# A graph network's edge products: float32 in place of six bfloat16 parts, with the mask in PSUM

**Profiler page.** One profiled execution on the slowest core, in us unless ns is written; L12 is line 12 of the kernel. 1 busy time (PEld: TensorE's weight loads), 2 busy tenths in 40 slices (PEclk: granted clock), 3 DMA queues, 4 the chain that ended last, 5 costly groups with the idle time before them and its releaser, 6 DMA issues. The chain is left out here.

```text
span 6955.8 us, 211275 instructions
## 1 busy us (share of the span) xinstructions
PE 4039.9 (58%) x94692; PEld 3831.8 (55%) x94692; DVE 3898.4 (56%) x3998; ACT 1722.0 (25%) x2121; POOL 5205.2 (75%) x4713
## 2 busy tenths in 40 slices
PE   3666666565544466666656544446666666654445
PEld 2666666565444466666656544446666665554444
DVE  6666665565444466666555544446666665554444
ACT  2222222222111222222222212122222222221112
POOL 3887887777777487878777777747778777777774
PEclk6777777776666677777777666567777777775666
DMA  2111111111111111111111111111111111111111
GB/s 57 25 24 24 25 24 27 28 28 28 24 24 24 42 24 24 25 24 24 28 27 29 27 25 24 24 42 25 24 24 24 25 27 28 27 27 25 24 25 38
DMA packets 228220, 190.95 MB, mean 27 GB/s; under 512 B 118915, under 2 KB 225958, under 8 KB 226726
## 3 DMA queue, kind: packets, MB, share of 16 engines
q0 software_dynamic: 150336, 115.76, 12.5%
q1 hardware_dynamic: 77158, 63.37, 3.2%
HBM read 172.40 MB, written 6.39 MB: 26 GB/s over the span
## 5 line engine op out<-in xcount | busy, mean ns | idle before, releaser
L601 POOL DMA_INDIRECT xg<-node_table,idx x4698 | 5181.6, 1103 | 1468.7 <-issue 1466.8
L652 DVE TENSOR_TENSOR work<-xg,mask 128x1536 uint32<-128x1536 uint32 (+2 forms) x2349 | 3118.9, 1382 | 2871.4 <-DMA xg<-node_table,idx 2822.3
L713 PE MATMUL ps<-hp,work 128*128 128x33 bf16 x86508 | 2521.0, 187 | 2497.3 <-DVE work L652 2381.6
L713 PEld LDWEIGHTS ps<-hp,work 128*128 128x128 bf16 x86508 | 2439.1, 103 | 2623.3 <-issue 2609.3
L757 ACT COPY mk<-ps 128x792 f32<-128x792 f32 (+2 forms) x783 | 1278.5, 1633 | 3738.9 <-PE ps L713 3714.3
L725 PE MATMUL ps<-mk,w 128*128 128x216 f32 (+2 forms) x5742 | 1018.9, 347 | 156.5 <-ACT mk L757 156.5
L725 PEld LDWEIGHTS ps<-mk,w 128*128 128x128 f32 x5742 | 988.9, 221 | 173.6 <-issue 165.6
L676 PE MATMUL ps<-w,ea 97*128 97x192 f32 x1602 | 418.1, 409 | 132.0 <-ACT msg_t L763 48.4
L676 PEld LDWEIGHTS ps<-w,ea 97*128 97x128 f32 x1602 | 331.1, 238 | 157.7 <-ACT msg_t L763 66.6
L763 ACT COPY msg_t<-ps 128x216 f32 (+2 forms) x87 | 25.8, 297 | 1040.7 <-PE ps L725 1040.7
L731 ACT ACTIVATE he<-ps 128x576 f32<-128x576 f32 x267 | 183.8, 688 | 262.5 <-PE ps L676 262.4
(11 more groups left out here) (107 smaller groups left out, 405.2 us busy)
## 6 DMA issues: line engine op xcount, KB each, us to landing
xg<-node_table,idx POOLq DMA_INDIRECT x4698
ea<-ea_t SPq DMA_DIRECT2D x267, 144.0 KB
w<-w_b SPq DMA_DIRECT2D x3, 2112.0 KB, 12.2
idx<-src_t SPq DMA_DIRECT2D x262, 9.0 KB, 3.9
node_table<-mk SPq DMA_DIRECT2D x9, 384.0 KB, 2.6
work<-x_rows SPq DMA_DIRECT2D x2, 1664.0 KB, 7.2
local<-local_of_edge SPq DMA_DIRECT2D x4, 832.0 KB, 4.8
out_rows<-mk SPq DMA_DIRECT2D x1, 1664.0 KB, 5.4
```

Source lines behind the costliest of these rows:

```text
L601: nc.gpsimd.indirect_dma_start(out=xg[:, s * SUBS + q, t, :], out_offset=None, in_=table, in_offset=bass.IndirectOffsetOnAxis(ap=idx[:, s, ...
L652: last = nc.vector.tensor_tensor(xm[:, q, a * SUB * w * PW:(a + 1) * SUB * w * PW].rearrange("p (t w c) -> p t w c", t=SUB, w=w), xg[:, s ...
L713: last = nc.tensor.matmul(ps[:, 2 * q + t // 3, u * K1:(u + 1) * K1], xb[:, a, t * ng + g, :], hp[:, s, b, q * SUB + t, :], start=n == 0, ...
```

**Timings so far.**

| | before |
|---|---|
| time, median of 3 runs | 7,001.66 us |
| span of the profiled execution | 6,955.8 us |
| GpSimd busy | 5,205.2 us (75%) |
| TensorE matmul busy | 4,039.9 us (58%) |
| VectorE busy | 3,898.4 us (56%) |
| ScalarE busy | 1,722.0 us (25%) |
| mean load of the DMA engines over the span | 27 GB/s |

**Task.**

```python
def _nnconv(x, src, dst, edge_attr, w1, b1, w2, b2, root_w, root_b):
    h = relu(edge_attr @ w1 + b1)                      # (200000, 16) -> (200000, 32)
    w_e = (h @ w2 + b2).reshape(-1, HID, HID)          # HID = 32
    msg = jnp.einsum('eh,eho->eo', x[src], w_e)
    agg = segment_sum(msg, dst, num_segments=N_NODES)
    cnt = segment_sum(ones, dst, num_segments=N_NODES)
    return agg / maximum(cnt, 1.0) + x @ root_w + root_b

for i in range(3):
    h = relu(_nnconv(h, src, dst, edge_attr, ...))     # all float32
```

**Change tried.** The node table and the gathered rows hold float32 (128 bytes a row), and the edge features stay float32, without a split. Masking is one float32 multiplication by a mask that lies in PSUM and is written by one comparison. Each unit is one float32 matmul. A sub-segment has 7 tiles, a segment 2 of them (14 tiles), a chunk 4 segments (56 tiles, 28 chunks a layer). The ring of masked rows has 4 slots instead of 3. The copy of the units writes contiguously, so that the chunk's products read their moving operand with a stride of 33 elements. The buffers of the edge network alternate between two PSUM banks. Renamed ring constants are left out here.

```diff
-SUB = 6
-SUBS = 3
+SUB = 7
+SUBS = 2
-SEGS = 3
+SEGS = 4
-RING = 3
+RING = 4
+XRING = 4
-WINDOWS = [(0, 11, 4), (11, 20, 3), (20, CHUNKS, 2)]
+WINDOWS = [(0, 11, 4), (11, 19, 3), (19, CHUNKS, 2)]
-PRODUCTS = [(0, 2), (0, 1), (0, 0), (1, 1), (1, 0), (2, 0)]
+BANK_UNITS = {4: 14, 3: 11, 2: 14}
...
-        xg = sb("xg", [P, GRING, SUB, ROW_W], U32)
-        mask = sb("mask", [P, RING, SEG, WMAX], I32)
+        xg = sb("xg", [P, GRING, SUB, HID])
+        he = sb("he", [P, RING, SEG, K1])
-        mk = sb("mk", [P, K1, CHUNK * NGMAX])
+        mk = sb("mk", [P, CHUNK * NGMAX, K1])
+        mask = ps[:, 6, 0:2 * SEG * WMAX].rearrange("p (s t w) -> p s t w", s=2, t=SEG)
...
                                     nc.vector.tensor_tensor(
-                                        eq[:, :, 0:w],
+                                        mask[:, s % 2, :, 0:w],
                                         local[...]..., iota_w[...]...,
-                                        ALU.is_equal).then_inc(mask_eq, 1)
-                                    nc.vector.tensor_scalar(mask[:, s, :, 0:w], eq[:, :, 0:w], -1, None,
-                                                            ALU.mult).then_inc(mask_set, 1)
+                                        ALU.is_equal).then_inc(mask_set, 1)
...
-                                        for a in range(PARTS):
-                                            last = nc.vector.tensor_tensor(
-                                                xm[:, q, a * SUB * w * PW:(a + 1) * SUB * w * PW]...,
-                                                xg[:, s * SUBS + q, :, a * PW:(a + 1) * PW]...,
-                                                mask[:, s, q * SUB:(q + 1) * SUB, 0:w]...,
-                                                ALU.bitwise_and)
-                                        last.then_inc(xm_done, 1)
-                                        (he_rest, he_middle or he_low of the next segment)
+                                        nc.vector.tensor_tensor(
+                                            xm[:, n % XRING, 0:SUB * w * HID]...,
+                                            xg[:, n, :, :]...,
+                                            mask[:, s % 2, q * SUB:(q + 1) * SUB, 0:w]...,
+                                            ALU.mult).then_inc(xm_done, 1)
...
-                                                for n, (a, b) in enumerate(PRODUCTS):
-                                                    last = nc.tensor.matmul(
-                                                        ps[:, 2 * q + t // 3, u * K1:(u + 1) * K1],
-                                                        xb[:, a, t * ng + g, :], hp[:, s, b, q * SUB + t, :],
-                                                        start=n == 0, stop=n == len(PRODUCTS) - 1)
+                                            last = nc.tensor.matmul(
+                                                ps[:, 2 * q + u // per, (u % per) * K1:(u % per + 1) * K1],
+                                                xm[:, n % XRING, u * P:(u + 1) * P],
+                                                he[:, s, q * SUB + t, :], start=True, stop=True)
...
                                     last = nc.tensor.matmul(contr[:, 0:CHUNK * ng], w2[:, k, :],
-                                                            mk[:, k, 0:CHUNK * ng], start=k == 0, stop=k == K1 - 1)
+                                                            mk[:, 0:CHUNK * ng, k], start=k == 0, stop=k == K1 - 1)
...
-                                        nc.scalar.copy(
-                                            mk[:, :, n * SUB * ng:(n + 1) * SUB * ng].rearrange(
-                                                "p k (b u) -> p b u k", b=2),
-                                            ps[:, 2 * q:2 * q + 2, 0:3 * ng * K1]...).then_inc(evac, 1)
+                                        for b in range(-(-SUB * ng // per)):
+                                            u0, u1 = b * per, min((b + 1) * per, SUB * ng)
+                                            last = nc.scalar.copy(
+                                                mk[:, n * SUB * ng + u0:n * SUB * ng + u1, :],
+                                                ps[:, 2 * q + b, 0:(u1 - u0) * K1]...)
+                                        last.then_inc(evac, 1)
```

More of the change, by code:

```diff
@@ L45 @@
 TPAD = TROWS * P
-RING = 3
+BRING = 3
+RING = 4
 GRING = SEGS * SUBS
+XRING = 4
 HE_SEGS = CHUNKS * SEGS + 2
-WINDOWS = [(0, 11, 4), (11, 20, 3), (20, CHUNKS, 2)]
+WINDOWS = [(0, 11, 4), (11, 19, 3), (19, CHUNKS, 2)]
 NGMAX = 4
@@ L83, in gnn_program @@
                 tile_scale, out):
-    table = nc.dram_tensor("node_table", (GPAD * JN, ROW_W), U32, kind="Internal").ap()
+    table = nc.dram_tensor("node_table", (GPAD * JN, HID), F32, kind="Internal").ap()
     local_dram = nc.dram_tensor("local_of_edge", (P, TPAD), F32, kind="Internal").ap()
@@ L115, in gnn_program @@
         msg_t = sb("msg_t", [P, NGMAX, TPAD])
-        onehot = sb("onehot", [P, RING, NGMAX + BAND], BF16)
+        onehot = sb("onehot", [P, BRING, NGMAX + BAND], BF16)
         w2 = sb("w2", [P, K1, P])
@@ L122, in gnn_program @@
         idx = sb("idx", [P, RING, SEG], U32)
-        xg = sb("xg", [P, GRING, SUB, ROW_W], U32)
-        eq = sb("eq", [P, SEG, WMAX], I32)
-        mask = sb("mask", [P, RING, SEG, WMAX], I32)
[L126 to L133, removed]
-        mk = sb("mk", [P, K1, CHUNK * NGMAX])
-        mk_flat = mk[:, :, :].rearrange("p k u -> p (k u)")
+        xg = sb("xg", [P, GRING, SUB, HID])
+        he = sb("he", [P, RING, SEG, K1])
+        XM_W = SUB * WMAX * HID
+        work = sb("work", [P, XRING * XM_W])
+        xm = work[:, :].rearrange("p (s w) -> p s w", s=XRING)
+        mk = sb("mk", [P, CHUNK * NGMAX, K1])
+        mk_flat = mk[:, :, :].rearrange("p u k -> p (u k)")
         XW = ROWS * JN * NODE_F
@@ L152, in gnn_program @@
         valid = mk_flat[:, 6256:6256 + TROWS * WMAX]
[L153 to L157, removed]
+        cnt_b = mk_flat[:, 3200:3200 + BRING * WMAX * HID // 2].bitcast(BF16).rearrange("p (d w) -> p d w", d=BRING)
+        he_ps = [ps[:, 4, 0:SEG * HID], ps[:, 7, 0:SEG * HID]]
+        contr = ps[:, 5, :]
+        mask = ps[:, 6, 0:2 * SEG * WMAX].rearrange("p (s t w) -> p s t w", s=2, t=SEG)
+        r_parts = work[:, 0:BRING * PARTS * 256].bitcast(BF16).rearrange("p (d a w) -> p d a w", d=BRING, a=PARTS)
+        r_rest = work[:, BRING * PARTS * 256:BRING * PARTS * 256 + BRING * 512].rearrange("p (d w) -> p d w", d=BRING)
         small = sb("small", [P, 8, ROWS * JN])
@@ L228, in _ @@
                 nc.gpsimd.memset(agg[:, :], 0.0)
-                nc.gpsimd.memset(hp[:, :, :, :, :], 0.0).then_inc(s_pool, 1)
+                nc.gpsimd.memset(he[:, :, :, :], 0.0).then_inc(s_pool, 1)
                 pool.wait_ge(s_pool, 4)
-                nc.gpsimd.memset(hp[:, :, 0, :, HID:K1], 1.0).then_inc(s_pool, 1)
+                nc.gpsimd.memset(he[:, :, :, HID:K1], 1.0).then_inc(s_pool, 1)
                 pool.wait_ge(s_dve, 8)
@@ L238, in _ @@
             def _(dve):
-                nc.vector.memset(ea[SUB * EDGE_F:SUB * EDGE_F + 1, :, :, :], 1.0)
+                nc.vector.memset(ea[0:1, :, :, :], 1.0)
                 dve.wait_ge(s_load, 80)
@@ L450, in _ @@
                         for c in range(TROWS):
-                            if c >= RING:
-                                act.wait_ge(s_pe, c - RING + 1)
+                            if c >= BRING:
+                                act.wait_ge(s_pe, c - BRING + 1)
                             w = JN * groups_of_block(c)
-                            nc.scalar.copy(cnt_b[:, c % RING, 0:w * HID].rearrange("p (w o) -> p w o", o=HID),
+                            nc.scalar.copy(cnt_b[:, c % BRING, 0:w * HID].rearrange("p (w o) -> p w o", o=HID),
                                            cnt[:, c, 0:w].unsqueeze(2).to_broadcast([P, w, HID])).then_inc(s_act, 1)
@@ L460, in _ @@
                         for c in range(TROWS):
-                            if c >= RING:
-                                dve.wait_ge(s_pe, c - RING + 1)
+                            if c >= BRING:
+                                dve.wait_ge(s_pe, c - BRING + 1)
                             tile_onehot(c).then_inc(s_dve, 1)
@@ L503, in gnn_program @@
         with nc.Fori(0, LAYERS) as layer:
-            h_r = work[:, 0:16 * P].rearrange("p (q w) -> p q w", q=4)
-            tab = mk_flat[:, 0:ROWS * JN * ROW_W]
-            tab_b = tab.bitcast(BF16).rearrange("p (c j s h) -> p c j s h", c=ROWS, j=JN, s=PARTS)
+            tab = mk_flat[:, 0:ROWS * JN * HID].rearrange("p (c w) -> p c w", c=ROWS)
             quads = [(q * 4, min(4, ROWS - q * 4)) for q in range(-(-ROWS // 4))]
@@ L512, in _ @@
                     for q, (c0, cn) in enumerate(quads):
[L513 to L516, removed]
+                        if q % 2 == 0:
+                            sp.wait_ge(s_dve, q // 2 + 2)
```

(122 more changed lines are left out.)

66 lines of the change are left out of this document (14 added, 52 removed).

**Estimate beforehand.** GpSimd's gathers were taken to bound the kernel: 4,704 at 1.25 us are 5,880 us, plus the remaining 352 us, less about 20, plus about 30, gave 6,240 us, range 6,110 to 6,520.

**Effect.** New time over old: 1.2016, so slower.

The kernel after takes 8,424.15 us, the median of 4 runs (8,406.74 to 8,425.82), against 7,002.86 us before (median of 4): a ratio of 1.2016 with a 95% interval of 1.1995 to 1.2036. It is 20% slower, where 6,240 us was forecast.

The account below looks back on a forecast made before the run.

Parts of the forecast that it names:

- the cost of the unit product: Float32 unit products on TensorE: at most 110 ns an instruction at 33 columns, so four units a tile take 0.88 us.
- the strided chunk products: Chunk products on TensorE: within about 0.35 us a tile for all non-unit products; the stride could push TensorE over the gathers.
- the gathers: GpSimd's gathers in the core loop: mask in PSUM ends their conflict with masking; 4,704 at 1.25 us take 5,880 us.
- the room TensorE had: TensorE in four-group windows: 0.88 plus about 0.35 us a tile, just under the gathers' 1.25 us.
- the case for slower: VectorE's single masking operation still blocks gathers, lasting 3.97 us with four groups: 7,850 us; slower had chance 0.05.
- the rest: Time beyond the gathers: 352 us stay, less about 20 for the node table, plus about 30 for the mask comparison.
- work that leaves TensorE buys nothing: Core loop before: TensorE waits for VectorE and both for gathers (6,650 of 7,002 us), so less TensorE work saves nothing.

**Why the prediction was wrong.**

The main cause of the measured 8,424 us is the float32 unit product, run by TensorE at half its clock. A unit, one 128 x 33 product of float32 operands, is two instructions of 203 ns on average, 5,853 us in all. The six bfloat16 products that it replaced took 29 ns each, 175 ns a unit and 2,521 us in all. TensorE became the engine that bounds the kernel, busy 8,162 of 8,424 us. With that one product's operands in bfloat16 (their lower parts left out) and all else as changed, the kernel took 6,229 us.

**The step that failed: the cost of the unit product.** The prediction reckoned at most 110 ns an instruction, from float32 products of 216 and 108 columns at 215 and 151 ns, drawn on as a line to 33 columns. At a granted clock of 1.00 an instruction took 112 ns, but the kernel hardly ever has that clock there: within microseconds of the units' start behind a chunk product it falls to 0.50 and stays there until the next chunk products, with TensorE busy without a gap, at 214 ns. Only 11% of the unit instructions start at 1.00. The prediction took its price from rows that are mostly of the higher clock and did not ask which clock a long stream of 33-column float32 products would be granted.

That its 110 ns came so near to the 112 ns was luck. The line through 215 and 151 ns takes the cost to fall with the columns, and the 151 ns are a mean over both clocks. The trace before shows chunk products of 108 columns at either one (window, its length, busy time and count of matmuls and of weight loads, granted clock, DMA share, GB/s; a count takes in the instructions that cross an edge):

```profile
1813.40:1818.45 5.05, 5.05 (x24) 5.05 (x24) 0.50 0.11 15
1818.45:1823.20 4.75, 4.75 (x44) 4.75 (x43) 0.99 0.17 21
```

By the recorded starts these are 213 ns an instruction at 0.50 and 112 ns at 1.00, the same as 33 columns took after the change: from 108 columns down, fewer columns bought nothing. So the price of the slow stretches stood in the trace before, and so did the low clock: from 601.1 to 605.4 us 144 of the narrow bfloat16 products ran at 0.50, though nearly without a gap. Those hardly suffer from it, with a median of 28 ns from start to start at 0.50 and 25 ns at 1.00, while the float32 ones cost nearly twice as much. At 110 ns the 28,896 instructions would be 3,180 us; they are 5,853, 2,670 us more. A 256-column bfloat16 matmul put behind every unit shows what hangs on this: the mean clock rose from 0.61 to 0.90 and the kernel took 6,681 us with more work in it. It changes the overlap on TensorE too, so not all of its 1,743 us can be put down to the clock; the 112 against 214 ns, in the kernel without it, can.

The Trainium skill, "TensorE: Matmul & The Clock Gate", section "Weight-path perf modes — Fast Weight Load (FWL) and DoubleRow", says that the fast weight load is used only where the operand is not float32. The traces agree with that in direction: the narrow product costs 35 ns in bfloat16 and 203 ns an instruction in float32, each with a 128-column weight load of its own. That 33 and 108 float32 columns cost the same fits a cost set by the weight load, but no run here separates the load from the product, so this is not shown.

**Mis-sized: the strided chunk products.** The prediction put them and the edge network at 0.35 us a tile and named the stride only as a risk. Read at a stride of 33 elements, 224 columns cost 406 ns an instruction, contiguous 226 ns (493.2 us for 2,178). In the windows with four groups the chunk products came to 884.9 us over 1,848 tiles, 0.48 us a tile, and with the edge network's 0.12 us to 0.60. Put back to contiguous, the kernel took 7,837 us, 587 less. With bfloat16 units and the stride kept it does not bind: the gathers set the time.

**Mis-sized: the room TensorE had.** The prediction saw TensorE at about 1.23 us a tile where the window has four groups, just under the gathers' 1.25, and still gave the gathers' time as the likeliest case, with an upper bound of 6,520 us. Measured, such a tile cost about 8 x 0.203 + 0.60 = 2.2 us. Even with every unit instruction at 112 ns it would be 0.90 + 0.60 = 1.50 us, which is 0.25 us over the gathers in each of 1,848 tiles: an estimate from these rows of about 6,240 + 460 = 6,700 us, still above the range. So either miss alone was enough: with contiguous chunk products and the units as they are, the kernel took 7,837 us. The unit products are the larger one by far. One priced term with so thin a margin, drawn from wider products, should have made the upper side far longer; and the case for slower was laid on the masking alone.

**Right: the gathers.** It said that a gather's start is held while VectorE works on two SBUF operands, and that the mask in PSUM ends this. After the change a gather lasts 944 ns instead of 1,103, beside masking operations of 3.89 us too. With bfloat16 units the kernel took 6,229 us, where the prediction's sum by gathers was 6,240: its gathers came to 5,921 us, forecast 5,880, and the rest to 308 us, forecast about 360. Moving the mask back to SBUF in that kernel made it 7,710 us, with gathers of up to 4.67 us, held until the masking operation ended; the prediction's price for such a kernel was 7,850. The Trainium skill, "SBUF — State Buffer", section "Who interferes with whom", says that a VectorE instruction with two SBUF inputs contends with a GpSimd instruction that reads SBUF and one with a single SBUF input, outside VectorE's two-port performance modes, does not; the pair 7,710 and 6,229 us agrees.

**Wrong as a consequence: "work that leaves TensorE buys nothing".** This fits the kernel before, where TensorE was busy for 58% of the span. The change did not take work off TensorE but more than doubled the busy time of its largest group, and that crossed over.

**What to carry to other kernels.**

Count instructions, weight loads and clock for a narrow float32 matmul, not products: one float32 product of 33 columns cost more (405 ns) than six in bfloat16 (175 ns). Price a TensorE term at the granted clock that the new stream itself will get, take both levels where rows do not settle it, and do not draw a cost down to fewer columns from means that mix the two. When one change removes one engine's limit, work out the next engine's load with a margin before believing the gain; here a mask in PSUM made the gathers cheap, and the units spent more than that.

**What the runs showed of the hardware.**

- A stream of narrow float32 products leaves TensorE at half clock though it is busy without a gap: 112 instructions in 23.94 us, in a stretch with a granted clock of 0.50. Behind chunk products at 1.00 the units started at 1.00 and were at 0.50 within microseconds. The Trainium skill, "TensorE: Matmul & The Clock Gate", in "What's actually happening", has a sustained busy TensorE at the full clock; by the busy time of this profile that did not hold here, and the measurement decides. Wide bfloat16 matmuls mixed in raised it to 0.90 on average.
- A low clock under narrow products is not special to float32: before the change, 144 bfloat16 products of 33 columns ran at 0.50 from 601.1 to 605.4 us. It costs them little (28 ns against 25 ns at 1.00), and float32 products of 33 columns nearly double (214 against 112 ns).
- A float32 product of 108 contiguous columns took as long as one of 33: 112 ns an instruction at 1.00 and 213 to 214 ns at 0.50.
- Those wide matmuls were nearly free: a float32 unit and a 256-column bfloat16 matmul took 0.25 us together at 1.00, where the unit's two instructions alone take 0.22 us.
- Reading float32 columns at a stride of 132 bytes as TensorE's moving operand cost 406 ns against 226 ns for 224 columns. By clock, with medians from start to start: strided 401 ns at 1.00 and 400 ns at 0.50, contiguous 189 and 373 ns. The stride takes away nearly all that the higher clock gives.
- A gather issued 0.13 us into a 3.89 us masking operation with two SBUF operands took 4.57 us; with one operand in PSUM the operation lasted as long and the gathers beside it took 0.94 us.
